# A two-block graph transformer: finished tiles of the one-head layers stay in SBUF, and expert result 1 goes to the next normalisation from SBUF

### Which function is being tuned?

```python
x = x + _L0_gnn_ref(_layernorm(x), W0..b2, src, dst)      # g0, g1, g2
x = x + _L0_ffn_ref(_layernorm(x)[None], router, w1, w2)[0]   # MoE 0
x = x + _L1_gnn_ref(_layernorm(x), edge_index, W1..b2)    # g3, g4
x = x + _L1_ffn_ref(_layernorm(x)[None], Wg, W1, b1, W2, b2)[0]   # MoE 1
```

### Which lines change?

- raw2 and raw4 are gone. `finish(j)` of a one-head layer writes its scaled sum into M.acc and adds a tile made ready before: `ready_nodes(j)` adds bias (and z in g2) to the residual tile in M.rawt. SP's new `load_residual` waits for `r_ready`, loads the mixture's constants and then the residual tiles, two ahead.
- VectorE runs `ready_nodes(0)` ahead of the weights, and, after the last weights, `finish(j)` and `norm_nodes(j)` tile by tile. TensorE runs `turn_nodes(t)` between the sums, at the places in NODES_AT: transposes of tile t and the logits of tile t-1. Tile 9 follows after the sums. Logits go to bank 7. ScalarE takes the root of tile t+1 ahead of the eviction of tile t, as before, now written out for all ten tiles.
- The expert weights are loaded as soon as the sums are done, b2 behind the placement. `add_loops` moves behind the gates of MoE 0.
- g3's `prep(t)` adds the two expert rows to M.acc, normalises from there and writes L.xin; x2 is still stored, but not loaded for g3. Gather buffers: three pairs (YG). The attention vectors and the second half of the projection weights are issued ahead of the stores of expert 7.
- The spill of g3's chunks is issued by ScalarE. Its first evictions into L.stage wait for the stores of two and four x2 tiles and for the normalisation of as many.
- SP waits for the stores of the first four result tiles in pairs.

```diff
+        NODES_AT = {3: [0], 4: [1], 5: [2, 3], 6: [4, 5], 7: [6], 8: [7], 9: [8]}
+        def load_residual(e, L, M):
+            e.wait_ge(L.r_ready, L.since["r_ready"] + 1)
+            e.dma_start(M.wr, M.router.rearrange("(k p) e -> p k e", p=128)).then_inc(M.c_in, 16)
+            e.dma_start(M.rbias, over(M.raw_bias)).then_inc(M.c_in, 16)
...
+            with e.Fori(0, HT) as i:
+                for u in range(2):
+                    t = 2 * i + u
+                    e.wait_ge(L.out_done, L.since["out_done"] + t + 1)
+                    e.dma_start(M.rawt[u], by_tile(M.res)[:, t, :]).then_inc(M.x_in[u], 16)
@@ moe_sync
-            for u in range(2):
-                store_outputs(EX - 2 + u)
+            store_outputs(EX - 2)
+            if following is not None:
+                load_vectors(e, following)
+                e.wait_ge(M.w_free, EX - 1)
+                load_projection(e, following, 1)
+            store_outputs(EX - 1)
@@ aggregate
+                        if L.H == 1:
+                            for t in NODES_AT.get(j, []):
+                                turn_nodes(e, L.moe, t)
+        def turn_nodes(e, M, t):
...
+            e.wait_ge(M.prepped, t + 1)
+            for g in range(2):
+                e.wait_ge(M.xt_ready, 2 * t + g + 2)
+                for k in range(4 * g, min(CK, 4 * g + 4)):
+                    ins = e.transpose(banks[g][:, (k % 4) * P:(k % 4 + 1) * P],
+                                      M.xn[t % 2][:, k * 128:(k + 1) * 128], ident[0:P, 0:P])
+                ins.then_inc(M.tp_ready, 1)
+            if t > 0:
+                route_nodes(e, M, t - 1)
@@ gat_vector
+                if L.spill:
+                    x = moes[0].acc[:, t, :]
+                    add_outputs(e, st, moes[0], t)
+                    e.wait_ge(moes[0].y_done, t + 1)
+                    norm_a(e, st, x, u, L.half_prep)
+                    e.wait_ge(L.x_free, L.since["x_free"] + t + 1)
+                    norm_b(e, st, L.xin[u], x, u, L.mid, L.since["mid"] + t + 1, L.prepped)
+                    return
...
+            def ready_nodes(j):
+                M, u = L.moe, j % 2
+                x = M.rawt[u]
+                if j == 0:
+                    e.wait_ge(M.c_in, 128 if M.bias else 112)
+                e.wait_ge(M.x_in[u], 16 * (j // 2 + 1))
+                st.add(e.tensor_tensor(x, x, M.rbias, ALU.add))
+                st.wait()
+                if L.add_z:
+                    st.add(e.tensor_tensor(x, x, L.z[:, j, 0:C], ALU.add))
+                    st.wait()
+            def norm_nodes(j):
...
+                norm_a(e, st, x, u, M.half_prep)
+                if 1 < j + 1 < T:
+                    ready_nodes(j + 1)
+                e.wait_ge(M.xt_ready, 2 * j + 1)
+                e.wait_ge(M.xn_out[u], 16 * (j // 2 + 1))
+                norm_b(e, st, M.xn[u], x, u, M.mid, j + 1, M.prepped)
...
+                ready_nodes(0)
                 head(0, 0, True, True, 0)
-                finish(0, 1)
+                for j in range(T):
+                    if j >= 2:
+                        finish(0, j // HT, [j % HT])
+                    norm_nodes(j)
```

More of the change, by code:

```diff
@@ L264, in graph_transformer @@
         z_heads = dram("z_heads", (4, N, 512))
-        raw = [dram(f"raw{i}", (N, C)) for i in range(3)] + [dram("raw3", (N, 2048)), dram("raw4", (N, C))]
+        raw = [dram(f"raw{i}", (N, C)) for i in range(2)] + [None, dram("raw3", (N, 2048)), None]
         x2 = dram("x2", (N, C))
@@ L338, in graph_transformer @@
             at = S_AT
-            L.xin = [carve(at + u * L.K, P, L.K) for u in range(2)]
-            at += 2 * L.K
+            if L.spill:
+                L.xin = [carve(XN_AT + u * L.K, P, L.K) for u in range(2)]
+                at = YG_AT + YG * 2 * C
+            else:
+                L.xin = [carve(at + u * L.K, P, L.K) for u in range(2)]
+                at += 2 * L.K
             if L.prep == "elu":
@@ L390, in graph_transformer @@
                 held = (L.H - 1) * L.D
-                L.stage = [carve(S_AT + 4 * N + u * held, P, held).rearrange("p (h f) -> p h f", h=L.H - 1) for u in range(2)]
+                L.stage = [carve(ACC_AT + u * held, P, held).rearrange("p (h f) -> p h f", h=L.H - 1) for u in range(2)]
             else:
@@ new lines, in graph_transformer @@
+            at += CK * EX
+            M.steps = carve(at, P, LIST)
+            at += LIST
+            M.order = carve(at, P, EX)
+            M.run = carve(at + EX, P, EX)
+            at += 2 * EX
+            M.node = carve(at, P, 2 * T)
+            at += 2 * T
+            M.b1 = carve(at, 128, EX * M.IC).rearrange("p (e c) -> p e c", e=EX)
+            at = KEPT_AT
+            M.slot_i = carve(at, P, 2 * T).bitcast(I32)
+            M.gate = [carve(at + (2 + k) * T, P, T) for k in range(2)]
@@ L432, in graph_transformer @@
             at += 4 * T
-            M.order = carve(at, P, EX)
-            M.run = carve(at + EX, P, EX)
-            at += 2 * EX
-            M.steps = carve(at, P, LIST)
-            at += LIST
             M.above = carve(at, P, 2 * T * LIST)
@@ L464, in graph_transformer @@
             M.gt = [carve(at + u * P, EX, P) for u in range(2)]
+            M.in_tile = M.above.rearrange("p (s k) -> p s k", s=2 * T)
+            M.in_row = carve(Z_AT, P, 2 * T * ST).rearrange("p (s k) -> p s k", s=2 * T)
+            M.yg = [[carve(YG_AT + (2 * v + k) * C, P, C) for k in range(2)] for v in range(YG)]
         G0 = S_AT
@@ L718, in _ @@
             p_is_free(e, layers[4])
-            moe_sync(e, moes[1], layers[4], None)
+            moe_sync(e, moes[1], None)
         def gat_gpsimd(e, L):
-            if L.spill:
-                with e.Fori(0, HT) as i:
-                    for u in range(2):
-                        t = 2 * i + u
-                        e.wait_ge(L.z_ready, L.since["z_ready"] + RING + len(L.chunks) * (t + 1))
-                        e.dma_start(z_heads[1:L.H, :, :].rearrange("h (t p) f -> p t h f", p=P)[:, t, :, :],
-                                    L.stage[u]).then_inc(L.spilled[u], 16)
             def store(h):
@@ L795, in _ @@
             for M in moes:
-                e.sem_inc(M.raw_free, 2)
+                e.sem_inc(M.xt_ready, 3)
+                for u in range(2):
+                    e.sem_inc(M.xn_out[u], 16)
                 e.sem_inc(M.y_sb, 1)
@@ L1182, in keep @@
                         e.wait_ge(L.scored, L.since["scored"] + t + 1)
+                    if L.spill and c == 1 and isinstance(i, int) and i == 0:
+                        held = 2 * (u + 1)
+                        e.wait_ge(moes[0].stored, 16 * held)
+                        e.wait_ge(L.prepped, L.since["prepped"] + held)
                     if L.spill and c == 1 and not (isinstance(i, int) and i == 0):
@@ L1194, in keep @@
                     ins.then_inc(L.z_ready, 1)
+                if L.spill:
+                    e.wait_ge(L.z_ready, L.since["z_ready"] + RING + NC * (t + 1))
+                    e.dma_start(z_heads[1:L.H, :, :].rearrange("h (t p) f -> p t h f", p=P)[:, t, :, :],
+                                L.stage[u]).then_inc(L.spilled[u], 16)
             mid(0, 0)
@@ L1317, in moe_scalar @@
         def moe_scalar(e, M):
-            e.sem_inc(M.xt_ready, 3)
-            for u in range(2):
-                e.sem_inc(M.xn_out[u], 16)
             def root(t, u):
@@ L1733, in head @@
                         finish(before, half, FINISH_AT[j % T])
+                        if L.H == 1 and j % T == 3:
+                            ready_nodes(1)
             if L.batched:
@@ L1911, in _ @@
                 gat_vector(e, st, layers[n])
-            add_loops(e)
             moe_vector(e, st, moes[0])
```

312 lines of the change are left out of this document (148 added, 164 removed).

### Where does the old version spend its time?

The page is one execution under the profiler, slowest core; times in us unless marked ns, Lnnn a source line. Parts: engine busy times, 40 slices in busy tenths (PEclk is TensorE's granted clock), DMA queues, the critical chain, the costliest instruction groups (busy, mean ns, idle before and its releaser), DMA issues.

```text
span 3694.4 us, 46491 instructions
## 1 busy us (share of the span) xinstructions
PE 2956.7 (80%) x14613; PEld 2181.0 (59%) x14614; DVE 1927.8 (52%) x3671; ACT 1221.7 (33%) x1947; POOL 235.1 (6%) x267
## 2 busy tenths in 40 slices
PE   6875899996589999679459529979995998935995
PEld 4542788883268888445347414448884554525773
DVE  6744999973589997262341123476641335133013
ACT  1111688871167777131013201133320223001110
POOL 0000000000000000000001200000000000000112
PEclk9887899998789999889659859979997999956996
DMA  1011112112111121201225631122213110123535
GB/s 62 0 39 53 45 51 66 54 32 70 46 48 57 60 60 30 70 14 30 90 101 181 196 140 50 51 71 76 79 40 115 45 45 5 30 107 105 181 115 171
DMA packets 98430, 266.18 MB, mean 72 GB/s; under 512 B 23909, under 2 KB 36655, under 8 KB 95437
## 3 DMA queue, kind: packets, MB, share of 16 engines
q1 hardware_dynamic: 64661, 186.03, 13.8%
q0 software_dynamic: 31056, 71.02, 7.4%
q10 hardware_dynamic: 2600, 7.68, 0.5%
HBM read 196.80 MB, written 70.30 MB: 72 GB/s over the span
## 4 chain that ended last, share of the span: by engine, by line
PE 38%; DMA 10%; DVE 4%; issue 2%; ACT 1%; SPq 1%; POOL 1%; ACTq 0%; POOLq 0%; DVEq 0%
PE psum L968 16%; PE psum L887 11%; DMA arena<-raw 5%; PE psum L1087 4%; PE psum L1096 4%; DMA arena<-y_rows,arena 2%; DMA arena<-x 1%; DMA arena<-xn_rows,arena 1%; DVE arena L1631 1%; PE psum L877 1%; POOL arena L777 1%; PE psum L1069 1%; PE psum L1074 0%; DVE arena L1633 0%; ACT arena L1366 0%
## 5 line engine op out<-in xcount | busy, mean ns | idle before, releaser
L887 PE MATMUL psum<-arena 128*125 128x384 f32 (+1 forms) x1840 | 664.7, 521 | 0.0
L968 PE MATMUL psum<-arena 125*125 125x256 f32 (+3 forms) x2400 | 626.5, 421 | 26.3 <-DVE arena L1633 26.2
L995 PEld LDWEIGHTS psum<-arena 125*125 125x125 f32 x4800 | 584.0, 192 | 69.2 <-DVE arena L1628 15.0
L995 PE MATMUL psum<-arena 125*125 (+1 forms) x4800 | 571.4, 272 | 13.3 <-DVE arena L1628 13.3
L968 PEld LDWEIGHTS psum<-arena 125*125 125x125 f32 x2400 | 449.7, 189 | 197.9 <-DVE arena L1633 41.9
L887 PEld LDWEIGHTS psum<-arena 128*125 128x125 f32 x1840 | 347.4, 191 | 290.9 <-issue 121.9
L985 PE MATMUL psum<-arena,spread 126*125 126x313 f32 (+1 forms) x1344 | 443.1, 454 | 32.1 <-DMA arena<-r_rows 18.8
L1628 DVE SCALAR_TENSOR_TENSOR arena<-arena,edge_counts 125x625 f32<-125x625 f32 x480 | 381.7, 805 | 83.7 <-ACT arena L1282 83.6
L1574 DVE CUSTOM_DVE_ANT_0 arena<-arena,no_edge_bias 125x1250 bf16<-125x1250 f32 x270 | 392.7, 1454 | 44.5 <-DMA arena<-el_rows 41.6
L1269 ACT ACTIVATE arena<-arena,el 125x625 f32<-125x625 f32 x480 | 386.3, 806 | 38.5 <-DMA arena<-el_rows 38.5
L1282 ACT ACTIVATE arena<-psum,el 125x625 f32<-125x625 f32 x336 | 262.7, 782 | 208.1 <-PE psum L985 185.7
(11 more groups left out here) (211 smaller groups left out, 2731.8 us busy)
## 6 DMA issues: line engine op xcount, KB each, us to landing
arena<-el_rows SPq DMA_DIRECT2D x51, 610.4 KB
arena<-in_L_ffn_W SPq DMA_DIRECT2D x16, 1152.0 KB, 9.5
y_rows<-arena SPq DMA_DIRECT2D x47, 384.0 KB, 2.4
arena<-raw SPq DMA_DIRECT2D x40, 375.0 KB
arena<-r_rows SPq DMA_DIRECT2D x24, 610.4 KB
arena<-in_L_w SPq DMA_DIRECT2D x16, 768.0 KB, 6.4
arena<-in_L_gnn_W SPq DMA_DIRECT2D x4, 3072.0 KB, 13.1
raw<-arena POOLq DMA_DIRECT2D x40, 250.0 KB, 2.8
```

What stands on the lines that cost most here:

```text
L887: ins = e.matmul(bank[0:P, 0:w], L.xt[u][:, k, :], L.w_sb[:, k, at:at + w], start=(k == 0), stop=(k == L.KT - 1))
L968: ins = e.matmul(banks[2 + 2 * (j % 2) + c][0:P, 0:w], Ph[half][:, s, d * P:(d + 1) * P], (L.zh[u] if L.spill else L.z)[:, s, at:at + w], ...
L995: ins = e.matmul(banks[2 + half][0:P, d * 65:(d + 1) * 65], Ph[half][:, s, d * P:(d + 1) * P], L.z[:, s, h, :], start=(s == 0), stop=(s == ...
```

### How fast was the old version?

| | us |
|---|---|
| median of three runs | 3683.69 |
| profiled execution | 3696.11 |
| its span, first to last instruction | 3694.4 |
| TensorE matmul busy | 2956.7 (80%) |
| VectorE busy | 1927.8 (52%) |
| ScalarE busy | 1221.7 (33%) |
| POOL busy | 235.1 (6%) |

### Did it help?

Run time went down by 5.0%.

| | before | after |
|---|---|---|
| median, us (range) | 3684.01 (3674.13 to 3684.68) | 3496.99 (3494.03 to 3499.42) |
| profiled execution, us (span, mean clock) | 3696.11 (3694.4, 0.881) | 3497.91 (3496.2, 0.912) |

The ratio is 0.9498, with a 95% interval of 0.948 to 0.9516: 187 us faster, where 211 were forecast. The profiled execution of before reached the second row half of g2 at 1639.57 and that of after at 1629.3. The code ahead of that row is the same; it is reached between 1624.8 and 1646.5 in the traces of this case, so I compare stretches from that row on. From there to the end the two traces differ by 187.9 us.

A forecast was written before the change was run, and what follows sets the result against it. No engine was short in three low-clock stretches (335 us) whose chain was 375 KB loads. Gains of 74.5 (g2), 78.5 (g4) and 59.9 (g3), less 2, made 211: 3683.7 to 3473 us, range 3445 to 3522.

The forecast's parts named there:

- Sums and tails: In g2 and g4, turns and routings between sums add 16 us per layer; the tail behind them is 8.5.
- Rival (b): In g2's and g4's sums, turns wait for VectorE: 64 us in all, 3537; chance 0.15, shared with another rival.
- Rival (c): In both layers' sums the clock falls to the lower level: 248 us in all, 3721; chance 0.03.
- since TensorE comes straight from sums at full clock: Behind g2's and g4's last sums: the reason to take 8.5 us for a tail of 8 to 10.5.
- New wait: Ahead of the sums, the first weights wait for constants and residual: 10.3 us late in g2, 9.6 in g4.
- Part 3: Expert result 1 reaches g3 from SBUF: gain 79.9 us, less 20 for expert 7's held stores, net 59.9.
- rival (a): At the end of MoE 0, expert 7's stores aren't held up: 3453 us; chance 0.17.
- g3's projections: In g3, projections were taken at 21.3 us per tile, with no loss counted.
- The two waits in the first evictions: In g3, they come due about when ScalarE waits for tile 3's root: up to 2 us, none taken.
- End of MoE 1: The last gathers of MoE 1 have three buffers for four: 2 us loss, bounds -1 and 6.

The follow-up runs named there:

- Experiment 1: The changed kernel with the first residual tile made ready behind the eleventh weight tile, not ahead of the first: 3475.56 us, ratio 0.9458.
- experiments 2: The changed kernel with SP issuing expert 7's stores ahead of the attention vectors and second half of the projection weights: 3508.76 us in one run.
- 5: The changed kernel with the vectors issued by ScalarE behind expert 0 and SP's second weight half behind expert 7's stores: 3491.28 us, ratio 0.9476.
- run 6: The changed kernel with expert 7's stores first, then the weights, the vectors last and waited for only ahead of the first scores: 3492.25 us, ratio 0.9468.
- experiment 7: The changed kernel with g3's expert-row additions one tile ahead of the scores: 3486.43 us, ratio 0.9481.
- 4: The changed kernel with the attention vectors issued by ScalarE behind expert 0, the weights left in place on SP: 3489.18 us, ratio 0.9471.
- 3: The changed kernel with the vectors and second weight half issued by ScalarE, not SP, ahead of expert 7: 3491.19 us, ratio 0.9498.
- 11: The changed kernel with the edits of Experiment 1, run 6 and experiment 7, four gather buffer pairs and no pair waits in MoE 1: 3458.42 us, ratio 0.9392.
- 12: The kernel of 11 with g3's two attention vectors broadcast over 128 partitions instead of 125: 3450.11 us, ratio 0.9381.

### Why was the prediction right, and where it was short?

*Sums and tails: right.* The turns cost 14.1 us in g2 for 16 forecast (first sum's end to last sum's: 116.6 before, 130.7 after), at clock 1.00, and 15.8 in g4 (116.6 and 132.4). Rival (b), turns that wait for VectorE, did not come: TensorE is not idle between these ends in either layer. Rival (c), a lower clock in the sums, came for 3 us in g4 and cost 1.7 us, not 124. In the thirteen traces with the change, 11 of 26 such layers take 132.4 us, at a mean clock of 0.987, and 15 take 130.7 at 1.00; each fall begins at the end of one of the two places with two turns in a row, and what decides whether it comes is open. The tail is 10.9 us for 8.5 (in 22 of the 26; about 9.5, at a clock of 0.81, in the other four). The step "since TensorE comes straight from sums at full clock" failed: TensorE is busy for 8.34 of these 10.9 us, the granted clock over them is 0.66, and the last transposes and logits took 1.51 and 4.86 us, the upper bound.

*New wait: right.* 11.8 and 9.9 us for 10.3 and 9.6. Experiment 1 takes it away and gets it back. In g2 the turns, 1.9 us cheaper than forecast, hide half of what this wait and the tail cost more.

*Part 3: right in mechanism.* Last output to first projection 31.15 us for 29.4. The stores were held 22.9 us for 20, and rival (a), that they aren't, is false: experiments 2, 5 and 6 show the stores landing in 2.3 to 2.7 us once the loads stand behind them. That SP's ring takes its descriptors in order, which the prediction cited from the Trainium skill (DMA: Bandwidth & Descriptors, Queues, rings and completion order), agrees with the 27.68 us. What the prediction did not see is that this order hides a second limit. Without the queue the same bytes slow the gathers on another queue, and the best of six other orders gives back 9 us of the 23.

*g3's projections: the step that failed.* "The two waits in the first evictions ... come due about when ScalarE waits for the square root of tile 3 anyway; I count up to 2 us and take none." The projections cost 9.5 us more, by another way than the one named: the additions that the change moved into g3 delay the statistics, the root and the eviction behind it, by about a microsecond of TensorE's time in seven tiles (7.3 us, and the matmuls take 21.0 us a tile in two pieces for 20.8 in one; experiment 7 gets all 9.5 back). The wait that was named holds ScalarE once, for 3.1 us, and TensorE does not wait for it. The prediction had counted these additions for the first projection alone and taken 21.3 us per tile from a trace in which they were not there.

*End of MoE 1: mis-sized.* "I take 2 us loss (bounds -1 and 6)": 8.3 to 8.8 in this trace, 5.1 to 8.8 over the eight traces that leave this end as in after. Buffers and pair waits together account for 2 to 7 of these; the pair waits on the stores, which the change put into both mixtures, were not priced at MoE 1 at all.

Together the projections and the end of MoE 1 (9.5 and 6.3), the stores and the way to the first projection (4.6), and the two layers (1.9 and 2.4) make the 25 us between 211 and 186.

### What carries over to other kernels?

When data stays on the chip, its round trip leaves the path, but the additions and normalisations that the round trip hid join another engine's order: go through that order tile by tile for the whole loop and not for its first tile alone. A load that is pulled forward is paid for where it runs, by the stores behind it on its queue and by the gathers beside it on the others; ask how many bytes must land before the next stage and whether the engines are already full, before choosing the queue. A wait that stands ahead of a long in-order run is worth moving behind the first items that don't need it: here one moved call took 23 us out of two stretches.

### What did the hardware show that was not expected?

- In the kernel before, while the two vector broadcasts over 125 partitions ran alone, five engines' worth of the sixteen was busy:

```profile
2170.00:2175.00 5.00, 0.00 (x0) 0.00 (x0) 0.00 (x0) 0.00 (x0) 0.00 (x0) 0.50 0.31 113
```

  The Trainium skill (DMA: Bandwidth & Descriptors, Why a DMA increments its semaphore by 16 and not by 1) says that a transfer uses the largest number of engines up to 16 that divides the slowest dimension of both its sides. For 125 that is 5 of 16, or 0.31, and the trace agrees. Over 128 partitions the slow tail disappears.
- A gather of 384 KB of expert rows took 3.8 and 4.2 us in run 6 with no loads beside it, 6.9 to 8.9 beside the 2 MB of the vectors (4) and 9.5 to 9.9 beside 5 MB (3). The fourth of the six 375 KB result gathers that POOL issues in a row took 17.1 us in after, beside 3 MB of loads, and 33 to 35 beside 8 MB (6, 11, 12), with the DMA share at 1.0.
- The granted clock stands at 0.66 over 10.9 us in which TensorE is busy for 8.34, right behind 130 us at 1.00. In 11 of 26 one-head layers it fell to 0.50 for 3 us in the midst of the sums, with no idle time of TensorE around it, each time at the end of one of the two places with two turns and two routings in a row.
